# Filter bias of a graph layer's edge sum: added by TensorE as a matmul, or written into PSUM by ScalarE

**Profile.** The page is one execution under the profiler, slowest core; times in us unless marked ns, Lnnn a source line. Parts: engine busy times, 40 slices in busy tenths (PEclk is TensorE's granted clock), DMA queues, the critical chain, the costliest instruction groups (busy, mean ns, idle before and its releaser), DMA issues. The chain is left out here.

```text
span 2952.5 us, 55326 instructions
## 1 busy us (share of the span) xinstructions
PE 2637.6 (89%) x16557; PEld 2092.0 (71%) x16557; DVE 2039.4 (69%) x5469; ACT 1491.3 (51%) x3964; POOL 1548.4 (52%) x1634
## 2 busy tenths in 40 slices
PE   0136479999999999999999999999999999959998
PEld 0135458888888888888888888888888888846665
DVE  9866346676666667667676666767766766667774
ACT  6524445555555555555555555555555555433332
POOL 0001276666666666666666666766666666400000
PEclk9988779999999999999999999999999999969997
DMA  3564333333333333333333333333333333212221
GB/s 141 233 275 140 122 93 105 98 99 102 96 104 96 100 105 92 105 98 98 103 96 102 98 99 105 93 104 101 95 105 96 101 100 97 74 51 85 83 86 49
DMA packets 122387, 312.00 MB, mean 106 GB/s; under 512 B 29222, under 2 KB 42983, under 8 KB 121694
## 3 DMA queue, kind: packets, MB, share of 16 engines
q0 software_dynamic: 92176, 244.12, 30.4%
q1 hardware_dynamic: 29436, 66.60, 6.4%
q10 hardware_dynamic: 722, 0.66, 0.1%
HBM read 272.79 MB, written 38.45 MB: 105 GB/s over the span
## 5 line engine op out<-in xcount | busy, mean ns | idle before, releaser
L811 PEld LDWEIGHTS ps_sum<-hot,msg 128*128 128x128 f32 x7840 | 1063.3, 192 | 375.0 <-issue 363.3
L811 PE MATMUL ps_sum<-hot,msg 128*128 128x44 f32 (+1 forms) x7840 | 1124.9, 283 | 0.0
L679 POOL DMA_INDIRECT epay<-pay,ids x784 | 740.6, 945 | 443.4 <-issue 245.0
L689 POOL DMA_INDIRECT got<-table,epay x784 | 765.7, 977 | 238.8 <-issue 232.4
L797 PE MATMUL ps_w<-wf,hT 128*128 128x512 f32 x1568 | 803.9, 594 | 0.0
L918 DVE TENSOR_TENSOR msg<-ps_w,got 128x256 f32<-128x256 f32 x784 | 331.5, 423 | 584.5 <-PE ps_w L797 540.3
L738 ACT ACTIVATE vu<-got,epay 128x128 f32<-128x128 f32 x2352 | 708.9, 393 | 10.4 <-DMA got<-table,epay 10.4
L725 ACT ACTIVATE hT<-ps_h 128x512 f32<-128x512 f32 x196 | 117.1, 597 | 906.1 <-PE ps_h L786 906.1
L920 DVE TENSOR_TENSOR msg<-ps_w,got 128x384 f32<-128x384 f32 x784 | 428.0, 546 | 0.0
L797 PEld LDWEIGHTS ps_w<-wf,hT 128*128 128x128 f32 x1568 | 302.5, 193 | 37.0
L796 PE MATMUL ps_w<-bias,ones 128*128 128x512 bf16 x784 | 301.5, 385 | 11.6 <-DVE msg L920 11.6
(11 more groups left out here) (179 smaller groups left out, 2874.3 us busy)
## 6 DMA issues: line engine op xcount, KB each, us to landing
x_t<-in_x SPq DMA_DIRECT2D x100, 250.0 KB
node_sums<-in_edges SPq DMA_DIRECT2D x1, 12544.0 KB, 34.7
pay<-node_sums POOLq DMA_DIRECT2D x1, 12544.0 KB, 36.9
epay<-pay,ids POOLq DMA_INDIRECT x784, 2.4
got<-table,epay POOLq DMA_INDIRECT x784
table<-table_rows POOLq DMA_DIRECT2D x50, 250.0 KB, 4.4
x<-in_x SPq DMA_DIRECT2D x25, 500.0 KB
out<-xl SPq DMA_DIRECT2D x25, 500.0 KB
```

Of the source, the lines that this page charges most:

```text
L679: pool.indirect_dma_start(pay[gr.slot][:, t, :], None, a["pay"], bass.IndirectOffsetOnAxis(ap=ids4[gr.slot][:, t:t + 1], axis=0)).then_inc ...
L689: pool.indirect_dma_start(got[gr.slot][:, t, :, :].rearrange("p b c -> p (b c)"), None, a["table"], bass.IndirectOffsetOnAxis(ap=pay[gr.sl ...
L811: last = nc.tensor.matmul(acc[:, cols, :].rearrange("p b w -> p (b w)"), m[:, b, :], hots.rearrange("p b w -> p (b w)"), start=(t == 0 and ...
```

**Timings so far.**

- time, median of 3 runs: 2951.19 us (2940.08 to 2953.05)
- profiled execution, its own time: 2954.29 us
- its span: 2952.5 us
- busy PE / PE weight load: 2637.6 us (89%) / 2092.0 us (71%)
- busy VectorE / ScalarE / GpSimd: 2039.4 us (69%) / 1491.3 us (51%) / 1548.4 us (52%)
- mean granted TensorE clock: 0.961

**Computes.**

```python
xs = x[:, :C] @ (W_in2f_s / np.sqrt(C))
xv = jnp.einsum('nci,cf->nfi', x[:, C:].reshape(n, C, 3), W_in2f_v) / np.sqrt(C)
sj, vj = xs[idx_j], xv[idx_j]                      # rows of each edge's source node
Yv = Y1_SCALE * r_ij / jnp.linalg.norm(r_ij, axis=-1, keepdims=True)
o0b = jnp.einsum('efi,ei->ef', vj, Yv) / np.sqrt(3.0)          # the dot product
s2 = jnp.stack([sj * Y0, o0b], axis=-1).reshape(e, 2 * F)
v2 = jnp.stack([sj[:, :, None] * Yv[:, None, :], vj * Y0], axis=2)
h = shifted_softplus(f_ij @ Wf1 + bf1)
W = (h @ Wf2 + bf2) * rcut_ij[:, None]             # the filter, with its bias bf2
m_s = s2 * W[:, :2 * F]
m_v = (v2.reshape(e, 2 * F, 3) * W[:, 2 * F:4 * F, None]).reshape(e, 6 * F)
agg = jax.ops.segment_sum(jnp.concatenate([m_s, m_v, ...], axis=1), idx_i, num_segments=n)
S = agg[:, :2 * F] @ (W1_s / np.sqrt(2 * F))
V = jnp.einsum('nmi,mc->nci', agg[:, 2 * F:8 * F].reshape(n, 2 * F, 3), W1_v) / np.sqrt(2 * F)
```

**Change tried.** ScalarE writes the bias, kept once in SBUF as a 128x512 f32 tile, into the PSUM bank of each tile ahead of the filter's matmul, which then adds onto it; the bf16 bias matmul goes. There are four banks `ps_w` in place of two, and the transposed edge values, which had a bank of their own (`ps_t`), share the hidden layer's bank, so their transpose waits for the end of the softplus of the group before and stands after the fourth tile where it stood after the second. ScalarE's order is another: the scalings of a group are made in two halves, with the softplus and seeds around them, and VectorE makes the softplus addition before it scales the one-hots. In `prepare`, splitting the bias into three bf16 parts is left out.

```diff
@@ prepare
-        bias_raw = sb("bias_raw", [1, D])
-        bias_left = sb("bias_left", [1, 3, 4, C])
-        bias_part = sb("bias_part", [1, 3, 4, C], BF16)
+        bias_raw = sb("bias_raw", [C, D])
...
-            act.dma_start(bias_raw[:, :], a["bf2"][:, 0:D]).then_inc(s_bias_raw, 16)
+            act.dma_start(bias_raw[:, :], a["bf2"][:, 0:D].to_broadcast([C, D])).then_inc(s_bias_raw, 16)
...
-                nc.scalar.copy(bias_left[:, 0, n, :], bias_raw[:, first:first + 2 * C - 1:2]).then_inc(s_bias, 1)
+                nc.scalar.copy(keep["bias"][:, n, :], bias_raw[:, first:first + 2 * C - 1:2]).then_inc(s_bias, 1)
...
@@ sum_edges
-        ps_t = ps("ps_t", [C, 512])
         ps_h = ps("ps_h", [C, GE])
-        ps_w = [ps(f"ps_w{t}", [T, 4, C]) for t in range(2)]
+        ps_w = [ps(f"ps_w{t}", [T, 4, C]) for t in range(TPG)]
...
-                    nc.scalar.copy(payT[gr.slot % 2][:, :], ps_t[:, 0:T]).then_inc(pay_copied.sem, 1)
+                    nc.scalar.copy(payT[gr.slot % 2][:, :], ps_h[:, 0:T]).then_inc(pay_copied.sem, 1)
...
-                def turn(gr):
-
-                    act.wait_ge(s_got[gr.slot], gr.use * 64 + 64)
-                    act.wait_ge(s_pay[gr.slot], gr.use * 64 + 64)
-                    dot_made.wait(act, gr.it - 1)
-                    for t in range(TPG):
+                def products(gr, tiles):
+
+                    if 0 in tiles:
+                        act.wait_ge(s_got[gr.slot], gr.use * 64 + 64)
+                        act.wait_ge(s_pay[gr.slot], gr.use * 64 + 64)
+                        dot_made.wait(act, gr.it - 1)
+                    for t in tiles:
                         for i in range(3):
                             last = nc.scalar.activation(vu[:, t, i, :], got[gr.slot][:, t, 1 + i, :], ACT.Copy,
                                                         scale=pay[gr.slot][:, t, UNIT + i:UNIT + i + 1])
-                    last.then_inc(vu_made.sem, 1)
+                    if TPG - 1 in tiles:
+                        last.then_inc(vu_made.sem, 1)
+
+                def seed(gr, t):
+
+                    msg_made.wait(act, gr.it * TPG + t - TPG)
+                    nc.scalar.copy(ps_w[t][:, :, :], keep["bias"][:, :, :]).then_inc(seeded.sem, 1)
...
                 def body(gr):
+                    seed(gr, TPG - 1)
                     if gr.later(1):
+                        products(gr.later(1), (0, 1))
                         softplus(gr.later(1))
-                    if gr.later(2):
-                        copy_pay(gr.later(2))
                     if not gr.first:
                         copy_sums(gr)
                     if gr.later(1):
-                        turn(gr.later(1))
+                        seed(gr.later(1), 0)
+                        seed(gr.later(1), 1)
+                        products(gr.later(1), (2, 3))
+                        seed(gr.later(1), 2)
+                    if gr.later(2):
+                        copy_pay(gr.later(2))
...
@@ TensorE
+            for w in ps_w:
+                nc.tensor.matmul(w[:, :, :].rearrange("p b c -> p (b c)"), keep["ident"][:, :],
+                                 keep["wf2"][:, :, :].rearrange("p b c -> p (b c)"), start=True, stop=True).then_inc(s_opened, 1)
...
                 def turn_pay(gr):
 
                     pe.wait_ge(s_pay[gr.slot], gr.use * 64 + 64)
-                    pay_copied.wait(pe, gr.it - 1)
-                    nc.tensor.transpose(ps_t[:, 0:T], pay[gr.slot][:, :, :].rearrange("p t r -> p (t r)"),
+                    h_done.wait(pe, gr.it - 1)
+                    nc.tensor.transpose(ps_h[:, 0:T], pay[gr.slot][:, :, :].rearrange("p t r -> p (t r)"),
                                         keep["ident"][:, :]).then_inc(pay_turned.sem, 1)
...
-                    h_done.wait(pe, gr.it - 1)
...
-                    msg_made.wait(pe, gr.it * TPG + t - 2)
-                    w = ps_w[t % 2][:, :, :].rearrange("p b c -> p (b c)")
-                    nc.tensor.matmul(w, keep["ones"][:, :], keep["bias3"][:, :], start=True, stop=False)
-                    nc.tensor.matmul(w, hT[gr.slot % 2][:, t * T:(t + 1) * T],
+                    seeded.wait(pe, gr.it * TPG + t)
+                    nc.tensor.matmul(ps_w[t][:, :, :].rearrange("p b c -> p (b c)"), hT[gr.slot % 2][:, t * T:(t + 1) * T],
                                      keep["wf2"][:, :, :].rearrange("p b c -> p (b c)"),
-                                     start=False, stop=True).then_inc(w_made.sem, 1)
+                                     start=False, stop=True, skip_group_check=True).then_inc(w_made.sem, 1)
...
-                        if t == 1 and gr.later(2):
+                        if t == 3 and gr.later(2):
                             turn_pay(gr.later(2))
...
@@ VectorE
-                        if t < 3 and gr.later(1):
-                            (columns, one_hots, scale_hots)[t](gr.later(1))
-                        if t == 2 and gr.later(1):
-                            add_softplus(gr.later(1))
-                        if t == 3 and gr.later(1):
-                            dots(gr.later(1))
+                        if gr.later(1):
+                            if t == 0:
+                                columns(gr.later(1))
+                            else:
+                                (one_hots, add_softplus, scale_hots)[t - 1](gr.later(1))
+                            if t == 3:
+                                dots(gr.later(1))
```

More of the change, by code:

```diff
@@ L209, in prepare @@
         s_bias_raw = sem("s_bias_raw")
-        s_bias_part = sem("s_bias_part")
         s_sq = sem("s_sq")
@@ L216, in prepare @@
         s_rstd = sem("s_rstd")
-        s_win = sem("s_win")
         s_keys = sem("s_keys")
@@ L303, in squares @@
                 nc.vector.tensor_tensor(rsq[:, 0, :], rsq[:, 0, :], rsq[:, 2, :], ALU.add).then_inc(s_rsq, 1)
[L304 to L309, removed]
             def units():
@@ L325, in _ @@
             nc.vector.memset(keep["half"][:, :], 0.5).then_inc(s_const, 1)
-            nc.vector.memset(keep["ones"][:, :], 1.0).then_inc(s_const, 1)
             nc.vector.memset(eps[:, :], EPS).then_inc(s_const, 1)
@@ L457, in _ @@
                                pattern=[[-1, C]], channel_multiplier=1).then_inc(s_id, 1)
[L459 to L463, removed]
             pool.wait_ge(s_unit, 3)
@@ L468, in _ @@
                 pool.dma_start(a["table"][i * P:(i + 1) * P, :], table_rows[i % 2][:, :]).then_inc(s_tab[i % 2], 16)
-            pool.wait_ge(s_win, 48)
             pool.wait_ge(s_pay_out, 16)
@@ L509, in _ @@
             squared.wait(act, NT - 1)
-            act.wait_ge(s_const, 5)
+            act.wait_ge(s_const, 4)
             nc.scalar.activation(std[:, :], ssq[:, :], ACT.Sqrt, scale=1.0 / D, bias=eps[0:P, 0:1]).then_inc(s_std, 1)
@@ L639, in sum_edges @@
         pay_turned = Steps(sem("pay_turned"), 2)
-        pay_copied = Steps(sem("pay_copied"), 1)
+        pay_copied = Steps(sem("pay_copied"))
         h_made = Steps(sem("h_made"))
@@ L645, in sum_edges @@
         h_done = Steps(sem("h_done"), 1)
+        s_opened = sem("s_opened")
+        seeded = Steps(sem("seeded"))
         w_made = Steps(sem("w_made"), 8)
@@ L710, in _ @@
             sum_copied.start(act)
-            pay_copied.start(act)
+            act.wait_ge(s_opened, TPG)
             with passes(act) as k:
@@ L751, in _ @@
                 softplus(g0)
+                for t in range(TPG - 1):
+                    seed(g0, t)
+                products(g0, range(TPG))
                 copy_pay(g0.later(1))
-                turn(g0)
                 def body(gr):
+                    seed(gr, TPG - 1)
                     if gr.later(1):
+                        products(gr.later(1), (0, 1))
                         softplus(gr.later(1))
-                    if gr.later(2):
-                        copy_pay(gr.later(2))
                     if not gr.first:
@@ L916, in messages @@
                     sum_made.wait(dve, (gr.it - 1) * TPG + t)
-                    m, w, x = msg[t], ps_w[t % 2], got[gr.slot]
+                    m, w, x = msg[t], ps_w[t], got[gr.slot]
                     nc.vector.tensor_tensor(m[:, 0:2, :], w[:, 0:2, :], x[:, t, 0:1, :].to_broadcast([T, 2, C]), ALU.mult)
@@ L1462, in build @@
                 "wf2": sb("wf2", [C, 4, C]),
-                "bias3": sb("bias3", [C, D], BF16),
-                "ones": sb("ones", [C, C], BF16),
+                "bias": sb("bias", [C, 4, C]),
                 "w1": sb("w1", [C, 4, C]),
```

**After the run.** The edit saved 0.6% of the run time.

The changed kernel takes 2933.60 us (median of 8 runs) where the kernel before, run beside it, takes 2951.72: a ratio of 0.994, 95% interval 0.9923 to 0.9956. It is faster by 18 us, where 150 were forecast.

The account below looks back on a forecast made before the run. TensorE was taken to bound the sum stage: 11.1 us a group less 0.87 leaves a floor of about 10.24, expected 10.3 to 10.4, gaining about 150 us of 170; most likely 2,800 us, range 2,775 to 2,880.

Parts of the forecast that it names:

- TensorE sets the pace, and the bias matmul is on the path that sets the end: Sum stage: TensorE busy 200.00 of 200 us; dropping four bias matmuls saves 0.87 us a group, 170 us over 196 groups.
- ScalarE has room for four more writes: Sum stage: four writes of about 0.6 us add 2.4 us to ScalarE's 6.0 us a group: 8.4 us, below TensorE.
- GpSimd has 0.17 us of slack: Sum stage: GpSimd needs 10.07 us a group, just under TensorE's new 10.24; the later transpose, releasing its fetches, may cost some.
- The way to slower, a chain on ScalarE that waits out the gather: Sum stage: ScalarE's in-order 8.4 us plus some 3 us waiting makes 11.4 us a group, about 3,010 us; slower 0.09.

**Why the prediction was wrong.**

The main cause: the change took about 147 us of work off TensorE (what the kernel before gains when its bias matmul alone is left out), and a ring of waits across three engines gave some 130 us of it back. Over the sum stage a pair of groups went from 22.29 to 22.14 us; with ScalarE's copy of the sums put ahead of the softplus and nothing else altered, it takes 20.80 us and the kernel 2807.67 us instead of 2933.60. So the ring costs 1.34 us a pair, which makes 131 us over 98 pairs; the whole kernel shows 126.

- **TensorE sets the pace, and the bias matmul is on the path that sets the end: right.** With that matmul alone left out of the kernel before, the time fell to 2806.12 us, ratio 0.951 (0.9477 to 0.9544). The size was a little off: 170 us were counted, 0.22 us a tile (0.87 us a group where four times 0.22 make 0.88), and 147 came. After a bias matmul the filter took a step of 0.86 us; in three tiles of eight it follows on 44-column matmuls without it, and takes 0.94. The Trainium skill, page "Perfetto Trace Analysis", section "Identifying the Most-Contended Engine", says that the busy share of matmuls is no good measure of how near TensorE is to its roofline, the most that it could do. The trace agrees as far as it goes: the busy share is 200.00 of 200 us both at 22.29 us a pair and at 20.80 with a matmul less, and the records overlap, so that the bias matmul is recorded with 0.39 us and takes a step of 0.22. It was right to count the step.
- **ScalarE has room for four more writes: right.** They were put at 0.6 us each and took 587 ns. With them left out the changed kernel took 2936.08 us, no less, and with the copy of the sums moved it carried them at 2807.67 us, as fast as the kernel that had neither writes nor bias matmul (2806.12).
- **GpSimd has 0.17 us of slack, and the later transpose "may cost some of it": the step that failed.** The forecast compared each engine's sum of work for a group with TensorE's, and took the largest, TensorE's 10.24 us with a little on top, for the time. What bound was no engine's sum but the length of a ring that passes through three of them: transpose, eight DMA issues by GpSimd, landing, ScalarE's scalings, softplus and copy of the sums, TensorE's `through_w1` and fourth tile, transpose. Two rounds read step by step take 21.69 and 22.38 us for two groups, beside a mean pair of 22.14, while TensorE needs 20.80. The slack was mis-sized, too: reckoned as the forecast did it, GpSimd needs (200 - 13.8) / 18 = 10.34 us a group in the changed kernel and not 10.07, against the 10.4 that TensorE needs.
- **The way to slower, a chain on ScalarE that waits out the gather: partly right; the wait was there, its size and what it cost were not.** It was put at 3 us of waiting in every group and a time of 3,010 us. The wait came in every second group (9 in 18 groups, 26.7 us), and what TensorE lost by it was 1.34 us a pair. ScalarE's load was not the limit; what it held up was the copy of the sums that TensorE waits for. Every link of that stood in the diff, and the durations of most in the trace of before, so the case could have been worked out at that size.

What made the ring long are, as the program and the timelines read, two moves of the change other than the bias write itself. The transpose shares the hidden layer's bank, so it comes after the fourth tile, and GpSimd's fetches, which wait for it, start later. And ScalarE scales half of the next group's rows ahead of the softplus and the copy of the sums, so that a gather which lands late holds up what `through_w1`, and behind it the next transpose, waits for. Relief at either place brings the gain: with GpSimd's fetch released by an earlier transpose, which cuts the ring, the time is 2812.69 us; with the copy of the sums ahead of the softplus, which shortens it, 2807.67. Both keep the change's other moves, VectorE's new order among them, so none of these is needed as a cause. In the kernel before, the late transpose alone changed nothing (2953.52 beside 2954.08 us). There ScalarE scaled the rows last; but TensorE held that pair at 22.29 us, so a ring shorter than this would not have shown. How much each of the two moves adds is therefore not shown. Not tried, either, is the change with the transpose in a bank of its own, which would make nine banks where the changed kernel uses eight.

**What to carry to other kernels.**

When a change takes work off the engine that sets the pace and touches the order of another, add up not only each engine's work but each ring of waits that it closes: from an issue through landing, the engine that works in order, and back to what releases the next issue, divided by the groups that the ring spans. A ring shows in the trace as waits of equal count that point at each other in a circle, with no engine full. It can be cut or shortened at its cheapest link: here by putting one copy ahead of the softplus, which gave 126 us without taking work from anyone. Once the ring is out of the way, look at the next engine before expecting more: here GpSimd, too, was full at the new pace.

**What the runs showed of the hardware.**

- ScalarE's write of 128x512 f32 into PSUM took 587 ns, in the same stretch as an exponential of that size from SBUF to SBUF of 630 ns. The Trainium skill, page "ScalarE: Activation LUTs", section "Step-by-step: what each stage is for", holds PSUM to be the quicker target for ScalarE. These two rows go the same way, but the functions differ, and an absolute value of that size read from PSUM and written to SBUF took 574 ns, so they do not settle it.
- A bf16 matmul with 512 columns ahead of an f32 one was not all loss: without it the f32 filter's step was 0.94 instead of 0.86 us wherever it followed directly on 44-column matmuls. In the trace the filter's weight loads start 0.21 us ahead of its matmul where that follows the bias matmul (1209.92 and 1210.13), and 0.03 us ahead where it follows 44-column matmuls (1211.69 and 1211.72). A weight load that hides behind the bias matmul would explain the difference; no run separates that.
- With the copy of the sums ahead of the softplus, TensorE (200.00 of 200 us busy) and GpSimd are both without a wait of note for another engine at 10.4 us a group: GpSimd's 154 indirect DMA issues took 153.38 us, with gaps of about 0.30 us between them, 47.0 us in all. The forecast put the eight issues of a group at 10.07 us; here they fill all of the 10.4. TensorE's own steps account for that pace (22.29 less 1.52 us of lost work is 20.77 us a pair, and 20.80 was measured). Whether GpSimd could go any faster, no run shows.
